# Pad rows written over the whole row scratch in the first stage, and two staging tiles for the attention values, in a decoder layer with eight experts

**Profile.** The page is one execution under the profiler, slowest core; times in us unless marked ns, Lnnn a source line. Parts: engine busy times, 40 slices in busy tenths (PEclk is TensorE's granted clock), DMA queues, the critical chain, the costliest instruction groups (busy, mean ns, idle before and its releaser), DMA issues.

```text
span 298.5 us, 6685 instructions
## 1 busy us (share of the span) xinstructions
PE 270.7 (91%) x2144; PEld 222.2 (74%) x2146; DVE 207.1 (69%) x717; ACT 165.6 (55%) x397; POOL 85.2 (29%) x132
## 2 busy tenths in 40 slices
PE   8999999999999999999999999998790589999950
PEld 4699987697788788779778778875670259999950
DVE  2458996877678678677876877866732627889870
ACT  2885557885476467458538646733510336777730
POOL 4013734001202201210220220221111302889884
PEclk9999999999999999999999999999688599999995
DMA  3999400060652662463364265255385021222110
GB/s 99 362 404 409 88 2 2 0 143 0 156 125 53 148 141 57 119 143 80 94 144 102 57 152 127 54 124 114 88 234 147 27 45 32 74 56 68 48 34 7
DMA packets 17825, 32.53 MB, mean 109 GB/s; under 512 B 2669, under 2 KB 11759, under 8 KB 17536
## 3 DMA queue, kind: packets, MB, share of 16 engines
q1 hardware_dynamic: 16400, 29.72, 37.9%
q0 software_dynamic: 1248, 2.14, 2.3%
q10 hardware_dynamic: 144, 0.26, 0.4%
HBM read 11.61 MB, written 5.22 MB: 56 GB/s over the span
## 4 chain that ended last, share of the span: by engine, by line
PE 60%; POOL 11%; DMA 9%; issue 7%; SPq 5%; DVE 3%; ACT 3%; POOLq 1%; DVEq 0%; ACTq 0%
PE b L695 8%; PE b L665 8%; POOL out L511 6%; PE b L637 5%; PE b L572 5%; PE b L629 5%; PE b L630 5%; PE b L631 5%; POOL kp_all L520 4%; PE b L639 4%; PE b L638 4%; PE b L676 4%; DMA z_all<-z_all 4%; SPq L387 2%; SPq L402 2%
## 5 line engine op out<-in xcount | busy, mean ns | idle before, releaser
L875 ACT ACTIVATE z_all<-b 128x512 f32<-128x512 f32 x60 | 34.8, 597 | 61.4 <-DMA z_all<-z_all 36.2
L477 POOL TENSOR_TENSOR ve<-mv,eps 128x1 f32<-128x1 f32 x16 | 2.9, 183 | 139.7 <-DVE mv L1131 139.6
L629 PE MATMUL b<-ctxt_hi,a_hi 96*128 96x256 f32 x128 | 37.4, 292 | 0.2 <-DVE split L1068 0.2
L630 PE MATMUL b<-ctxt_lo,a_hi 96*128 96x256 f32 x128 | 36.1, 282 | 0.0
L631 PE MATMUL b<-ctxt_hi,a_lo 96*128 96x256 f32 x128 | 36.1, 282 | 0.0
L868 ACT ACTIVATE kp_all<-b 128x512 f32<-128x512 f32 x64 | 33.8, 624 | 0.6
L947 ACT ACTIVATE kp_all<-b,kp_all 128x128 f32<-128x128 f32 x92 | 26.3, 371 | 13.1 <-PE b L780 13.1
L695 PE MATMUL b<-z_all,pt_sb 128*64 128x128 f32 x512 | 33.1, 285 | 0.3 <-issue 0.2
L665 PE MATMUL b<-kp_all,x1t_all 128*64 128x512 f32 x128 | 30.3, 595 | 0.0
L695 PEld LDWEIGHTS b<-z_all,pt_sb 128*64 128x64 f32 x512 | 29.3, 142 | 1.3 <-issue 0.7
L637 PE MATMUL b<-b_hi,ctxt_hi 96*128 96x512 f32 x64 | 28.1, 440 | 0.0
(11 more groups left out here) (140 smaller groups left out, 584.2 us busy)
## 6 DMA issues: line engine op xcount, KB each, us to landing
z_all<-z_all SPq DMA_DIRECT2D x60, 256.0 KB, 4.5
ew_all<-in_experts SPq DMA_DIRECT2D x1, 2576.0 KB, 15.2
routed_rows<-pad_row SPq DMA_DIRECT2D x8, 264.0 KB, 3.6
w_all<-in_w SPq DMA_DIRECT2D x1, 2048.0 KB, 19.6
kp_all<-routed_rows SPq DMA_DIRECT2D x23, 66.0 KB, 1.9
x_in<-in_x SPq DMA_DIRECT2D x2, 512.0 KB, 6.2
x1t_all<-in_xt SPq DMA_DIRECT2D x3, 256.0 KB, 4.1
keyt_in<-in_ctxt SPq DMA_DIRECT2D x8, 96.0 KB, 5.3
```

The lines of the kernel that those rows point to most:

```text
L629: mm(half, ah, ctxt_hi[:, q, :], start=True, stop=False)
L630: mm(half, ah, ctxt_lo[:, q, :], start=False, stop=False)
L875: m = a(z_in[:, :, 2 * g:2 * g + 2, :], o.rearrange("p (a c d) -> p a c d", a=2, c=2), ACT.Copy)
```

**Old kernel.**

- time, median of 3 runs: 300.71 us (299.99 to 301.44)
- the profiled execution: 300.56 us, its span 298.5 us
- TensorE matmul busy: 270.7 us, 91% of the span
- VectorE, ScalarE, GpSimd busy: 207.1, 165.6, 85.2 us
- granted TensorE clock, mean: 0.957 of full
- moved by DMA: 32.53 MB

**Task.**

```python
def layer(x, ctx):                                  # (32, 64, 128), (32, 64, 96)
    g = gelu(x @ key.T)                             # 512 parameter tokens
    x = layernorm(x + (g / norm(g) * sqrt(512)) @ value)
    q, k, v = heads(x @ Wq), heads(ctx @ Wk), heads(ctx @ Wv)      # 16 heads of 64
    x = layernorm(x + (softmax(q @ k.T / 8) @ v) @ Wo + bo)
    logits = x @ Wr + br                            # 8 experts, each token goes to the best
    e, gate = argmax(logits), max(softmax(logits))
    y = gate * (gelu(x @ W1[e] + b1[e]) @ W2[e] + b2[e])
    return layernorm(x + y)
```

**Patch.** The scratch loses the extra rows of each region (a region is now 2,048 rows long) and is filled with pad rows as a whole, in nine transfers of SyncE's queue right behind the first loads; no pads are written later, and the count after pair 12 is gone. The first scatter waits for the fill. The values of odd pairs are staged in a second tile, which takes the place of the input `x` once that has been read.

```diff
--- before.py
+++ after.py
@@ -37,10 +37,11 @@
     TILES = NT + E - 1
     ROUNDS = -(-TILES // U)
     LAST = TILES - U * (ROUNDS - 1)
-    REGION = T + P
+    REGION = T
     SPARE = TILES - NT
-    PADDED = NT - 3
-    PADS = NT - PADDED + 1
+    PADS = 5
+    CHUNKS = (E * NT + SPARE) // PADS
+    assert CHUNKS * PADS == E * NT + SPARE and CHUNKS % 3 == 0
     ROW = D + 4
     GATE, TOKEN = D, D + 1
     EW = F + FC + D
@@ -95,7 +96,8 @@
 
 
         z_all = sb("z_all", [P, 4, 2, HP, D])
-        z_in = z_all[:, 3, :, :, :]
+        x_in = sb("x_in", [P, NB, 4, D])
+        z_in = (z_all[:, 3, :, :, :], x_in[:, :, :, :].rearrange("p (a e) b d -> p a (e b) d", a=2))
         zf = z_all[:, :, :, :, :].rearrange("p a b e d -> p (a b e d)")
         wqt = zf[:, 0:1024].rearrange("p (c n) -> p c n", n=D)
         wo_in = zf[:, 1024:2048].rearrange("p (c n) -> p c n", n=D)
@@ -110,7 +112,6 @@
         sq2 = kf[:, 6144:7168].rearrange("p (c t) -> p c t", c=2)
         ss_sb = kf[:, 7168:8192].rearrange("p (a t) -> p a t", a=2)
 
-        x_in = sb("x_in", [P, NB, 4, D])
         ssv = sb("ssv", [P, 4])
         inv = sb("inv", [P, 4])
         r1 = sb("r1", [P, 2, 4, D])
@@ -164,7 +165,6 @@
         skip_n = sb("skip_n", [1, TILES])
         expert_of = sb("expert_of", [1, TILES], I32)
         row_of = sb("row_of", [1, TILES], I32)
-        pad_at = sb("pad_at", [1, E], I32)
 
 
 
@@ -256,7 +256,7 @@
         scat_ok = [sem(f"scat_ok{n}") for n in range(3)]
 
         count_ps, tab, table_ok = sem("count_ps"), sem("tab"), sem("table_ok")
-        pad_at_ok, pad_ok, spare_ok = sem("pad_at_ok"), sem("pad_ok"), sem("spare_ok")
+        pad_ok = sem("pad_ok")
 
         xs_ok = [sem(f"xs_ok{n}") for n in range(U)]
         xst_ps, xst_ok, ew_ok, h_ps, h_ok, y_ps = (sem("xst_ps"), sem("xst_ok"), sem("ew_ok"), sem("h_ps"),
@@ -370,9 +370,11 @@
             sp.dma_start(w2_all[:, :, :, :], w2).then_inc(experts_in_ok, 16)
 
             sp.wait_ge(const_ok, CONSTS)
-            for n in range(SPARE):
-                sp.dma_start(routed[E * REGION + P * n:E * REGION + P * (n + 1), :], pad_row[:, 0, :]
-                             ).then_inc(spare_ok, 16)
+            padded = routed.rearrange("(p c k) r -> p c (k r)", c=CHUNKS, k=PADS)
+            for n in range(0, CHUNKS, 3):
+                sp.dma_start(padded[:, n:n + 3, :],
+                             pad_row[:, :, :].rearrange("p k r -> p (k r)").unsqueeze(1).broadcast_to([P, 3, PADS * ROW])
+                             ).then_inc(pad_ok, 16)
 
             def ctx_load(n):
                 sp.wait_ge(ctxt_lo_ok, n - 1)
@@ -384,7 +386,7 @@
                 wait(sp, o2_ps, p - 2)
                 for b in range(2):
                     for h2 in range(2):
-                        sp.dma_start(z_all[L * h2:L * (h2 + 1), p % 3, b, :, :], z_in[L * b:L * (b + 1), h2, :, :]
+                        sp.dma_start(z_all[L * h2:L * (h2 + 1), p % 3, b, :, :], z_in[p % 2][L * b:L * (b + 1), h2, :, :]
                                      ).then_inc(z_in_ok[p % 3], 16)
 
             ctx_load(2)
@@ -397,13 +399,8 @@
 
 
 
-            sp.wait_ge(pad_at_ok, 1)
-            for e in range(E):
-                at = sp.value_load(pad_at[0:1, e:e + 1], min_val=e * REGION, max_val=e * REGION + T + P - PADS * P)
-                sp.dma_start(routed[bass.ds(at, PADS * P), :].rearrange("(c p) r -> p c r", p=P), pad_row[:, :, :]
-                             ).then_inc(pad_ok, 16)
             sp.wait_ge(table_ok, 1)
-            sp.wait_ge(spare_ok, 16 * SPARE)
+            sp.wait_ge(pad_ok, 16 * CHUNKS // 3)
             for n in range(3):
                 sp.wait_ge(scat_ok[n], 16 * len(range(n, NT, 3)))
 
@@ -480,8 +477,8 @@
 
             def scatter(p):
 
-                if p == PADDED:
-                    pl.wait_ge(pad_ok, 16 * E)
+                if p == 0:
+                    pl.wait_ge(pad_ok, 16 * CHUNKS // 3)
                 waits_apart(pl, (row_ok, p + 1), (pos_ok, p + 1))
                 at = posi[:, p % 3:p % 3 + 1].bitcast(U32)
                 g.indirect_dma_start(out=routed, out_offset=bass.IndirectOffsetOnAxis(ap=at, axis=0),
@@ -708,17 +705,14 @@
 
                 pe.wait_ge(oh_ok, p + 1)
                 wait(pe, seen_up, p)
-                if p == PADDED:
-                    pe.wait_ge(pad_at_ok, 1)
                 o = rank_bank if p < NT - 2 else last_rank_bank
                 mm(o, before_b[:, :], oh_b[:, p % 2, :], start=True, stop=False)
                 mm(o, ones_b[:, :], seen_b[:, :], start=False, stop=True).then_inc(rank_ps, 1)
 
-            def expert_counts(pairs):
-
-                pe.wait_ge(seen_up, pairs)
-                o = rank_bank if pairs < NT else last_rank_bank
-                mm(o, ones_b[:, :], seen_b[:, :], start=True, stop=True).then_inc(count_ps, 1)
+            def expert_counts():
+
+                pe.wait_ge(seen_up, NT)
+                mm(last_rank_bank, ones_b[:, :], seen_b[:, :], start=True, stop=True).then_inc(count_ps, 1)
 
             def slot(p):
 
@@ -730,8 +724,6 @@
                 if p >= 1:
                     ranks(p - 1)
                 attend(p)
-                if p == PADDED:
-                    expert_counts(PADDED)
                 if p + 2 < NT:
                     cross_scores(p + 2)
                 for n, g in enumerate(values_of(p)):
@@ -764,7 +756,7 @@
             x2_transpose(NT - 1)
             router_logits(NT - 1)
             ranks(NT - 1)
-            expert_counts(NT)
+            expert_counts()
             fill(bank[5], 22)
 
 
@@ -870,9 +862,11 @@
                     z_copy(a, n, 1, 0, ACT.Copy)
                     m = z_copy(a, n, 1, 1, ACT.Copy)
                 else:
-                    if g == 0 and at >= 2:
-                        act.wait_ge(z_in_ok[(at - 1) % 3], z_total(at - 1))
-                    m = a(z_in[:, :, 2 * g:2 * g + 2, :], o.rearrange("p (a c d) -> p a c d", a=2, c=2), ACT.Copy)
+                    if at == 1:
+                        act.wait_ge(r1_ok, NB)
+                    elif g == 0 and at >= 3:
+                        act.wait_ge(z_in_ok[(at - 2) % 3], z_total(at - 2))
+                    m = a(z_in[at % 2][:, :, 2 * g:2 * g + 2, :], o.rearrange("p (a c d) -> p a c d", a=2, c=2), ACT.Copy)
                 m.then_inc(kz_ok, 1)
 
             def exps(p):
@@ -897,12 +891,12 @@
                 a(x2t[:, :], bank[7][:, 0:P], ACT.Copy).then_inc(x2t_ok, 1)
 
             def slot(p):
-                if p == PADDED:
+                if p == NT - 3:
                     prob_copy(p)
                 exps(p + 1)
                 if p >= 1:
                     group_copy(number[values_of(p - 1)[3]])
-                if p != PADDED:
+                if p != NT - 3:
                     prob_copy(p)
                 for g in keys_of(p):
                     group_copy(number[g])
@@ -1176,19 +1170,13 @@
             def slot(p):
                 if p >= 1:
                     choose(p - 1)
-                if p == PADDED:
-                    read_ranks(p - 1)
                 softmax_end(p + 1)
                 if p % 2 == 0 and p // 2 + 2 < CB:
                     split_ctx(p // 2 + 2)
-                if p >= 1 and p != PADDED:
+                if p >= 1:
                     read_ranks(p - 1)
                 add_x1(p)
                 stats2(p)
-                if p == PADDED:
-                    dve.wait_ge(count_ps, 1)
-                    v.tensor_tensor(pad_at[:, :], rank_bank[0:1, :], region_base[0:1, :], ALU.add
-                                    ).then_inc(pad_at_ok, 1)
                 if p >= 1:
                     finish_row(p - 1)
                 norm2(p)
@@ -1229,7 +1217,7 @@
                 ins.then_inc(tab, 1)
                 dve.wait_ge(tab, steps[0])
 
-            dve.wait_ge(count_ps, 2)
+            dve.wait_ge(count_ps, 1)
             dve.wait_ge(seen_ok, 6)
             counts = last_rank_bank[0:1, :]
```

**Predicted.** TensorE was taken as the limit between about 60 and 200 us, with two waits on the path at that stage's end. 2.2 + 6.4 - 0.4 = 8.2 us saved gave 292.5 us, range 289.5 to 296.5.

**After the run.** The kernel now needs 3.3% less time.

| | before | after |
|---|---|---|
| time, median | 300.35 us (299.96 to 301.44) | 290.41 us (289.82 to 291.26) |
| ratio, 95% interval | | 0.9666 (0.9628 to 0.9703) |
| span of the profiled execution | 298.5 us | 288.3 us |
| TensorE matmul busy | 270.7 us | 266.5 us |
| granted TensorE clock, mean | 0.957 | 0.984 |

The account below looks back on a forecast made before the run.

Parts of the forecast that it names:

- The end behind the pads: End of stage two: without pads GpSimd's scale of pair 15 starts at 224.60 us, not 230.97 us; 6.4 us less.
- 0.4 us given back: After GpSimd's earlier scale of pair 15: VectorE's routing of pair 14 falls into the same place, taking back some 0.4 us.
- all that lies behind: After the scale of pair 15 and VectorE's routing of pair 14: a fixed chain to the end.
- The staging tile: End of stage two: ScalarE's last copy ends near 211.2 us instead of 213.46 us; last two attention steps 2.2 us earlier.
- ScalarE's waits for the tile cost nothing: Between about 60 and 200 us: TensorE is busy all the time, so these waits cost nothing.
- The fill costs nothing: Behind the first loads: 9.12 MB end near 55 or 67 us, before values wanted at about 76 us; no stall.

**Why the prediction held.**

**Main cause.** Forecast were 292.5 us, 8.2 us less than the kernel before; measured were 290.41 us, 9.9 us less, and 10.2 us in the spans of the two profiles. The gain comes from two waits at the end of the cross attention. GpSimd had stood for 9.4 us in front of the pads, with the scale of the last pair behind it in its program; that scale now starts 0.1 us after its variance instead of 6.4 us after it. And ScalarE had stood for 7.0 us in front of the single staging tile; the last pair's variance is now there 4.0 us earlier. 6.3 + 4.0 us make the 10.3 us by which the scale starts earlier, and the span is 10.2 us shorter. Each part alone was run: the early fill alone saved 5.2 us (295.18 us), the second tile alone 3.0 us (297.38 us). Of the 2.0 us between forecast and profiles 1.8 us lie in the staging tile's part.

**The end behind the pads: right.** The forecast was 6.4 us for the wait and 0.4 us given back where VectorE's routing of pair 14 falls into the same place. The gap between variance and scale shrank by 6.3 us. The scale and that routing took 1.06 us to the normalised row instead of 0.88 us, so 0.2 us were given back, and the router's steps behind it, now at full clock, gained some 0.36 us (from that row to the last scatter 4.62 us instead of 4.98 us). The forecast had taken all that lies behind for fixed; behind the last scatter 0.26 us were lost again.

**The staging tile: right in kind, too small.** The term was 2.2 us and measured 4.0 us. The copies do end one copy behind TensorE, as forecast. Two things were missed. The values themselves came 0.6 us earlier. The forecast had said that ScalarE's waits for the tile cost nothing between 60 and 200 us; one of them cost TensorE 0.30 us near 158 us, and none did so there in the kernel after. That the rest of the 0.6 us is the tile's is not shown: 0.2 us of it were there at 76 us already. And the larger: the clock. I had taken TensorE's times as they stood. But the idle time that the change removes was what had brought the clock down: before, attention of pair 14 ran right behind it at half clock, 3.62 us, and after at full clock, 1.97 us, which is 1.65 of the 4.0 us. (2.2, 0.6 and 1.65 us are 0.4 us too much; these were lost ahead of that attention, 0.27 us of them where ScalarE, early now, waits for VectorE.) The runs bear the clock out: in the three kernels with one tile, whatever became of the pads, the same 32 matmuls took 3.62 to 3.68 us, in the three with two tiles 1.97 us. The Trainium skill's page "TensorE: Matmul & The Clock Gate", section "What's actually happening", says that the gate knows a half and a full level, set by how busy the array has been; the granted clock of 0.54 before and 1.00 after in the 6.5 us behind the gap agrees.

**The two parts together: by the medians more than their sum, within the noise.** Alone the early fill saved 5.2 us and the second tile 3.0 us, together 9.9 us, 1.7 us more. Each of these savings is known to about 1.3 us either way, so that the excess itself is not shown. The traces show where each alone lost some: with the tile alone, 0.8 us of the earlier variance went into the wait for the pads, which rose to 10.8 us; with the fill alone, the clock came back later than in the kernel before, and the variance 1.1 us later. The first follows from the order of the transfers. The second was seen in one profile, and whether it comes in each execution is open.

**The fill costs nothing: right, with less to spare than it looks.** The forecast had it end near 55 us at the rate of the loads. The DMA engines were full until 53 us, at about 386 GB/s, and moved 75 GB/s from 54 to 55 us and next to nothing after that. The first thing wanted behind it is not the values at about 76 us, as I wrote, but the context of the next pairs, which VectorE reads at 65.8 us in the kernel after; some 10 us were to spare. The page "DMA: Bandwidth & Descriptors" of the Trainium skill, section "Queues, rings and completion order", says that each engine takes descriptors of a ring in ring order; that is the behaviour seen when a second fill of the same size was put behind the first, where the context issued at 66.2 us, behind both, was there at 80.3 us. The kernel then took 306.62 us, 16.2 us more, though the second fill served no one.

**What the wait for the pads was.** With the pads as late as before, and only the scale of the last pair moved ahead of the wait in GpSimd's program, the kernel took 297.45 us. By the medians that is 2.9 us of the 5.2 us that the early fill gives, for moved lines and no added traffic; both are known to about 1.2 to 1.8 us. The forecast named the order, the scale behind the scatter behind the wait, but counted the 6.4 us as a gain of having no late pads. About half was to be had from the order alone. The rest is that three scatters still had to follow the pads, 1.3 us apart: the last started 2.7 us after its position was ready, and 0.8 us after it with the early fill alone.

**What to carry to other kernels.**

When one engine waits long for a transfer, look at what stands behind the wait in its program and does not need it: moving that ahead gave about half of the gain here. A large write was free here in a stretch where the DMA was idle, but its bound is the first thing wanted from the same queue behind it, and here that was a small load and not the large transfer. When a gap of TensorE on the path is closed, add to the gap what the matmuls behind it had lost to the clock, 1.65 us for 32 matmuls here.

**What was not expected of the hardware.**

A long queue of transfers held its issuer. These rows of the kernel after are SyncE's queue in the first stage:

```profile
11.44 0.44 SPq L370 DMA_DIRECT2D w_all<-in_w  x1
11.92 30.71 SPq L375 DMA_DIRECT2D routed_rows<-pad_row  x9
42.67 3.68 SPq L381 DMA_DIRECT2D keyt_in<-in_ctxt  x2
```

A load of 2,048 KB was issued in 0.44 us, but the nine fills took 30.71 us. In the kernel with a second fill behind the first, the nine transfers of that one took 2.6 us each (23.39 / 9), which is the time that one's 990 KB take at the measured 386 GB/s: they were issued at the speed at which they were moved. So the program of SyncE itself was held until 42.67 us, and the next context loads were issued only then. Nothing that was issued behind them was wanted before 65.8 us, so here it cost nothing.
